# Linear attention and a quantised feed-forward layer: two products of a head's high rows become one, and the rounding moves to ScalarE

### Which function is being tuned?

```python
q, k, v = split(layernorm(x) @ qkv_w.T + qkv_b)        # 16 heads of 32
q = relu(q) + 1e-6 ; k = relu(k) + 1e-6
kv = cumsum(einsum('bhld,bhle->bhlde', k, v), axis=2)
num = einsum('bhld,bhlde->bhle', q, kv)
den = maximum(einsum('bhld,bhld->bhl', q, cumsum(k, axis=2))[..., None], 1e-6)
x = x + (num / den) @ out_w.T + out_b
x2 = layernorm(x)
x_scale = maximum(abs(x2).max() / 127, 1e-5)           # one scale for the whole tensor
x_int8 = clip(round(x2 / x_scale), -128, 127)
x = x + (x_int8 @ weight_int8.T) * x_scale * weight_scale.T + bias
```

### Which lines change?

- The two float16 halves of the values stand side by side in one buffer, 2 x 33 columns for each head.
- For seven of the eight heads of a half, one product of 66 columns takes the high scores with both halves of the values. Its first 33 columns go to the head's place in the bank, its last 33 to a place 264 columns further on. The eighth head keeps three products.
- ScalarE copies the second part of the seven heads, and the eighth head, from PSUM to a new buffer `num`, VectorE adds the first part of the seven to it, and the multiplication by the inverse denominator is in two pieces that read `num`.
- The next chunk's `outputs` waits for that addition, no longer for the multiplication.
- In the second phase ScalarE writes the scaled tile as int16, and VectorE only copies it to bfloat16. ScalarE reads the scales in place, and the copy of them in front of each round is gone.
- The lists of the last chunks are in another order on all four engines.

```diff
-            v_hi = buf(one, "v_hi", [P, 2, GROUP, HEADS, VW], F16)
-            v_lo = buf(one, "v_lo", [P, 2, GROUP, HEADS, VW], F16)
+            v_halves = buf(one, "v_halves", [P, 2, GROUP, HEADS, 2, VW], F16)
+            v_hi, v_lo = v_halves[:, :, :, :, 0, :], v_halves[:, :, :, :, 1, :]
...
+            o_st = bank("o_st", [P, 3, 512])
+            o, st = o_st[:, 0:2, :], o_st[:, 2, :]
+            o_flat = o_st[:, :, :].rearrange("p a n -> p (a n)")
+            o_parts = [o_flat[:, a * 512:a * 512 + 2 * HB * VW].rearrange("p (s h w) -> p s h w", s=2, w=VW) for a in range(2)]
...
                     if half == 0:
                         if c > 0:
-                            pe.wait_ge(attn_ready, upto(c - 1))
+                            pe.wait_ge(num_ready, upto(c - 1))
...
                     for n in range(HB):
                         h = half * HB + n
-                        for am, vp in ((am_hi, v_hi), (am_hi, v_lo), (am_lo, v_hi)):
-                            mm = pe.matmul(o[:, half, n * VW:(n + 1) * VW], am[:, c % 2, h // HG, h % HG, :],
-                                           vp[:, par, c % GROUP, h, :], start=clear,
-                                           stop=(n == HB - 1 and am is am_lo), skip_group_check=True)
-                            clear = False
+                        high, low = am_hi[:, c % 2, h // HG, h % HG, :], am_lo[:, c % 2, h // HG, h % HG, :]
+                        dst = o[:, half, n * VW:(n + 1) * VW]
+                        if n < APART:
+                            pe.matmul(o_parts[half][:, :, n, :], high, v_halves[:, par, c % GROUP, h, :, :],
+                                      start=clear, stop=False, skip_group_check=True)
+                        else:
+                            pe.matmul(dst, high, v_hi[:, par, c % GROUP, h, :], start=False, stop=False, skip_group_check=True)
+                            pe.matmul(dst, high, v_lo[:, par, c % GROUP, h, :], start=False, stop=False, skip_group_check=True)
+                        mm = pe.matmul(dst, low, v_hi[:, par, c % GROUP, h, :], start=False, stop=(n == HB - 1), skip_group_check=True)
+                        clear = False
                     mm.then_inc(o_ready, 1)
...
+                def copy_low(c):
...
+                    if c > 0:
+                        act.wait_ge(attn_ready, upto(c - 1))
+                    act.wait_ge(o_ready, upto(c, 2))
+                    act.activation(num[:, :, :, :], o[:, :, APART * VW:(APART + HB) * VW].rearrange("p a (h w) -> p a h w", w=VW)[:, :, :, 0:D],
+                                   ACT.Copy).then_inc(low_copied, 1)
...
-                    dve.wait_ge(o_ready, upto(c, 2))
+                    dve.wait_ge(low_copied, upto(c))
...
+                    dve.tensor_tensor(num[:, :, 1:HB, :], o[:, :, 0:APART * VW].rearrange("p a (h w) -> p a h w", w=VW)[:, :, :, 0:D],
+                                      num[:, :, 1:HB, :], ALU.add).then_inc(num_ready, 1)
...
-                    dve.tensor_tensor(attn[:, :, :].rearrange("p (a h) d -> p a h d", a=2),
-                                      o[:, :, 0:HB * VW].rearrange("p a (h w) -> p a h w", w=VW)[:, :, :, 0:D],
-                                      rden[:, :, :].unsqueeze(3).to_broadcast([P, 2, HB, D]), ALU.mult).then_inc(attn_ready, 1)
+                    rows = attn[:, :, :].rearrange("p (a h) d -> p a h d", a=2)
+                    dve.tensor_tensor(rows[:, :, APART:HB, :], num[:, :, 0:1, :],
+                                      rden[:, :, APART:HB].unsqueeze(3).to_broadcast([P, 2, 1, D]), ALU.mult)
+                    dve.wait_ge(num_ready, upto(c))
+                    dve.tensor_tensor(rows[:, :, 0:APART, :], num[:, :, 1:HB, :],
+                                      rden[:, :, 0:APART].unsqueeze(3).to_broadcast([P, 2, APART, D]), ALU.mult).then_inc(attn_ready, 1)
...
-            u = buf(two, "u", [P, DEEP, E])
+            u = buf(two, "u", [P, DEEP, E], I16)
...
-                    own = affine[:, 0] if first else cur
+                    own = affine[:, i]
...
-                    dve.tensor_scalar(xq[:, t % DEEP, :], u[:, t % DEEP, :], ROUND_MAGIC, ROUND_MAGIC, ALU.add, ALU.subtract
-                                      ).then_inc(xq_ready, 1)
+                    dve.tensor_copy(xq[:, t % DEEP, :], u[:, t % DEEP, :]).then_inc(xq_ready, 1)
```

More of the change, by code:

```diff
@@ L16 @@
 I32 = mybir.dt.int32
+I16 = mybir.dt.int16
 P = 128
@@ L26 @@
 EXPONENT_BITS = 0x7F800000
-ROUND_MAGIC = 12582912.0
 def build(nc, x, qkv_wt, qkv_b, qk_b, out_wt, out_b, ffn_wt, ffn_scale, ffn_bias, out):
@@ L60, in build @@
     HB = HEADS // 2
+    APART = HB - 1
     AHEAD = 2 * GROUP
@@ L176, in build @@
         attn_ready = sem("attn_ready")
+        low_copied = sem("low_copied")
+        num_ready = sem("num_ready")
         st_ready = sem("st_ready")
@@ L278, in build @@
             attn = buf(one, "attn", [P, HEADS, D])
+            num = buf(one, "num", [P, 2, HB, D])
             at_hi = buf(one, "at_hi", [P, EC, P], F16)
@@ L288, in build @@
             sc = bank("sc", [P, 2, HG, CHUNK])
-            o = bank("o", [P, 2, 512])
-            st = bank("st", [P, 512])
+            o_st = bank("o_st", [P, 3, 512])
+            o, st = o_st[:, 0:2, :], o_st[:, 2, :]
+            o_flat = o_st[:, :, :].rearrange("p a n -> p (a n)")
+            o_parts = [o_flat[:, a * 512:a * 512 + 2 * HB * VW].rearrange("p (s h w) -> p s h w", s=2, w=VW) for a in range(2)]
             misc = bank("misc", [P, 512])
@@ L526, in _ @@
                 mask(N - 4, 0)
+                mask(N - 4, 1)
+                add_bias(N - 4)
+                mask(N - 4, 2)
                 split_qk(N // GROUP - 1, 0)
                 split_values(N - 3)
-                add_bias(N - 4)
+                add_bias(N - 3)
                 split_qk(N // GROUP - 1, 1)
-                mask(N - 4, 1)
-                mask_state(N - 5)
-                mask(N - 4, 2)
                 mask(N - 4, 3)
                 split_qk(N // GROUP - 1, 2)
+                mask_state(N - 5)
                 mask(N - 3, 0)
+                add_bias(N - 2)
+                split_qk(N // GROUP - 1, 3)
                 split_state(N - 5)
-                split_qk(N // GROUP - 1, 3)
                 mask(N - 3, 1)
-                add_bias(N - 3)
                 mask_state(N - 4)
                 mask(N - 3, 2)
-                split_values(N - 2)
-                add_bias(N - 2)
                 split_state(N - 4)
                 mask(N - 3, 3)
+                split_values(N - 2)
+                split_values(N - 1)
+                mask_state(N - 3)
                 mask(N - 2, 0)
                 mask(N - 2, 1)
-                split_values(N - 1)
                 mask(N - 2, 2)
-                mask_state(N - 3)
+                split_state(N - 3)
                 mask(N - 2, 3)
-                split_state(N - 3)
+                mask_state(N - 2)
                 mask(N - 1, 0)
-                mask_state(N - 2)
+                split_state(N - 2)
                 mask(N - 1, 1)
-                split_state(N - 2)
                 mask(N - 1, 2)
@@ L729, in keys_values @@
                         for n, (kp, vp) in enumerate(terms):
-                            mm = pe.matmul(st[:, i * 4 * VW:(i + 1) * 4 * VW], kn[:, kp, g, :],
-                                           vp[:, par, c % GROUP, 4 * g:4 * g + 4, :].rearrange("p h w -> p (h w)"),
+                            mm = pe.matmul(st[:, i * 4 * VW:(i + 1) * 4 * VW].rearrange("p (h w) -> p h w", w=VW), kn[:, kp, g, :],
+                                           vp[:, par, c % GROUP, 4 * g:4 * g + 4, :],
                                            start=(i == 0 and n == 0), stop=(i == 1 and n == len(terms) - 1), skip_group_check=True)
@@ L817, in _ @@
                     scores(n + 1, 1)
+                keys_values(N - 6, 1)
+                transpose_attn(N - 7)
                 scores(N - 5, 2)
-                keys_values(N - 6, 1)
                 project_v(N // GROUP - 2, 1)
-                transpose_attn(N - 7)
-                scores(N - 5, 3)
-                transpose_x(N - 1)
                 outputs(N - 6, 0)
                 outputs(N - 6, 1)
+                transpose_x(N - 1)
+                project_out(N - 7)
+                scores(N - 5, 3)
                 transpose_keys(N - 5)
@@ L829, in _ @@
                 scores(N - 4, 1)
-                project_out(N - 7)
+                project_qk(N // GROUP - 1, 1)
+                project_qk(N // GROUP - 1, 2)
                 outputs(N - 5, 0)
-                project_qk(N // GROUP - 1, 1)
-                transpose_attn(N - 6)
[L834 to L839, removed]
+                keys_values(N - 5, 0)
+                scores(N - 4, 2)
+                scores(N - 4, 3)
+                outputs(N - 5, 1)
+                project_qk(N // GROUP - 1, 3)
+                scores(N - 3, 0)
+                transpose_attn(N - 6)
```

(128 more changed lines are left out.)

### What does the profiler show before the change?

How to read it: one execution, slowest core, us unless ns; L and a number is a source line. 1 busy time by engine, 2 the same in 40 slices (tenths; PEclk the granted TensorE clock), 3 DMA queues, 4 the chain that set the end, 5 groups by cost and what they waited for, 6 DMA issues and landing times. The chain is left out here.

```text
span 1106.5 us, 30806 instructions
## 1 busy us (share of the span) xinstructions
PE 1068.3 (97%) x11591; PEld 789.6 (71%) x11604; DVE 805.3 (73%) x1540; ACT 701.1 (63%) x1258; POOL 875.0 (79%) x1087
## 2 busy tenths in 40 slices
PE   5899999999999999999999999999999999986998
PEld 3677777777778777777778777877777777762443
DVE  6687676777776777677677677667767766687887
ACT  6666656666566656656666666565665566635996
POOL 3387887788887888888778877778888878883999
PEclk9999999999999999999999999999999999997999
DMA  7223333333333333333333333333333333243994
GB/s 266 61 56 97 97 87 97 87 81 86 94 87 90 85 90 94 97 89 86 96 78 90 87 92 85 90 87 90 97 97 87 87 87 87 49 127 119 366 354 189
DMA packets 74982, 120.80 MB, mean 109 GB/s; under 512 B 16465, under 2 KB 16977, under 8 KB 74834
## 3 DMA queue, kind: packets, MB, share of 16 engines
q1 hardware_dynamic: 74304, 118.29, 36.5%
q10 hardware_dynamic: 530, 0.54, 0.2%
HBM read 36.97 MB, written 31.46 MB: 62 GB/s over the span
## 5 line engine op out<-in xcount | busy, mean ns | idle before, releaser
L598 PE MATMUL unit<-xt_hi,w_hi 128*128 128x256 f16 x1000 | 273.6, 274 | 4.8 <-ACT relu L925 1.9
L598 PE MATMUL unit<-xt_hi,w_lo 128*128 128x256 f16 x1000 | 273.7, 274 | 0.0
L598 PE MATMUL unit<-xt_lo,w_hi 128*128 128x256 f16 x1000 | 273.7, 274 | 0.0
L925 ACT ACTIVATE relu<-unit,qk_bias_scaled 128x256 f32<-128x256 f32 x250 | 117.8, 471 | 178.6 <-PE unit L598 175.6
L1232 DVE SCALAR_TENSOR_TENSOR x_ring<-sc,x_ring 128x512 f16<-128x512 f32 x256 | 175.3, 686 | 52.6 <-ACT x_ring L967 49.0
L441 POOL TENSOR_TENSOR qk_lo<-f_t,qk_hi 128x512 f16<-128x512 f32 x128 | 148.7, 1163 | 52.1 <-ACT qk_hi L944 52.1
L967 ACT ACTIVATE x_ring<-sc 128x512 f16<-128x512 f32 x256 | 148.1, 591 | 63.4 <-PE sc L647 63.4
L458 POOL TENSOR_SCALAR_AFFINE_SELECT x_ring<-x_ring 128x512 f16<-128x512 f16 x256 | 164.3, 642 | 25.5 <-DVE x_ring L1232 24.7
L460 POOL TENSOR_SCALAR_AFFINE_SELECT x_ring<-x_ring 128x512 f16<-128x512 f16 x256 | 168.4, 658 | 0.0
L598 PEld LDWEIGHTS unit<-xt_hi,w_hi 128*128 128x128 f16 x1000 | 98.0, 98 | 24.5 <-ACT relu L925 2.9
L598 PEld LDWEIGHTS unit<-xt_lo,w_hi 128*128 128x128 f16 x1000 | 98.1, 98 | 16.9
(11 more groups left out here) (210 smaller groups left out, 2750.6 us busy)
## 6 DMA issues: line engine op xcount, KB each, us to landing
stack<-qk_hi SPq DMA_DIRECT2D x504, 64.0 KB, 2.0
xs<-x SPq DMA_DIRECT2D x64, 256.0 KB, 2.7
stack<-qk_lo SPq DMA_DIRECT2D x256, 64.0 KB, 2.0
out<-res SPq DMA_DIRECT2D x64, 256.0 KB, 3.6
x_spill<-xs SPq DMA_DIRECT2D x56, 256.0 KB, 2.2
x_ring<-x_spill SPq DMA_DIRECT2D x56, 256.0 KB, 4.4
stack<-qkv_wt SPq DMA_DIRECT2D x6, 512.0 KB, 8.2
x_ring<-out_wt SPq DMA_DIRECT2D x1, 1024.0 KB, 12.1
```

The source lines that it names most:

```text
L598: mm = pe.matmul(dst[:, 0:GT], wp[:, k, f:f + P], xp[:, g % 2, k, :], start=(n == 0), stop=(n == len(terms) - 1))
L925: act.activation(relu[:, i % 4, :], src[:, 0:GT], ACT.Relu, bias=qk_bias_scaled[:, f:f + 1]).then_inc(qk_done, 1)
```

### How fast was the old version?

| what | value |
|---|---|
| median of three runs | 1107.83 us (1107.23 to 1109.25) |
| the profiled execution's own time | 1108.21 us |
| span of the profiled execution | 1106.5 us |
| TensorE busy | 1068.3 us, 97% of the span |
| TensorE weight loads | 789.6 us, 71% |
| VectorE busy | 805.3 us, 73% |
| ScalarE busy | 701.1 us, 63% |
| GpSimd busy | 875.0 us, 79% |
| granted TensorE clock, mean | 0.994 of full speed |

### What was predicted before the run?

The prediction took TensorE to bound the first phase, and TensorE and GpSimd to be full in the second. Its sum was 1107.8 - 18.6 + 1.2 + 1.3 = 1091.7 us; it predicted 1091 us, range 1085 to 1098.

### Did it help?

The edit saved 1.7% of the run time.

The changed kernel takes 1089.41 us in the median (1088.52 to 1090.29, four runs), the kernel before 1108.12 us beside it (1107.23 to 1109.25). The ratio is 0.983, with a 95% interval of 0.981 to 0.985: 18.7 us faster, where 1091 us were predicted.

A forecast was written before the change was run, and what follows sets the result against it.

The forecast's parts named there:

- the saving of the products: First phase, TensorE: merging two of three products for 14 of 16 heads in 64 chunks was to save 18.6 us.
- the loss at the end of the phase: End of first phase: 1.2 us of saving written off for the last four chunks, 1.3 us added for the longer chain.
- the gain of the second phase: Second phase: nothing was counted for the changed rounding on VectorE, 637 ns a tile.
- TensorE binds the first phase, and the merged product shortens its list: First phase: TensorE busy 199.91 of 200.00 us from 200 to 400 us, so shortening its list should shorten the phase.
- A head falls from 76.2 to 55.4 ns, 18.6 us in all: First phase, TensorE: a 66-column product estimated at 30 ns, a head down to 55.4 ns, 896 heads giving 18.6 us.
- The copy and the longer VectorE work cost the loop nothing: First-phase loop: a 591 ns ScalarE copy and about 0.7 us more VectorE work per chunk were to find room.
- the feared wait of TensorE: First phase, way to slower: TensorE waits 0.5 us in each of 64 chunks, 32 us, ending about 1121 us; slower 0.07.
- the 14 that were taken for the room: First-phase loop: a chunk was taken as 14 us, with room in the engines for the added copy and VectorE work.
- At the end of the phase 2.5 us are lost against the full saving: End of first phase, TensorE busy 15.01 of 20 us: 1.2 us of saving written off, 1.3 us added for the chain.
- what the new order of the lists does: Last chunks of the first phase: their new order was counted as nothing.
- The second phase gains nothing, because TensorE and GpSimd are full and VectorE's rounding is not the limit: Second phase: TensorE at 19.89 and GpSimd at 20.00 of 20 us, VectorE's rounding 637 ns a tile; nothing counted.
- the 30 + 25.4 ns that were estimated: First phase, TensorE: per head, one merged 66-column product at 30 ns plus one 33-column product at 25.4 ns, 55.4 ns.

### Why the forecast of the time was right, and where its steps were not

The forecast was 1091 us, and 1089.41 us were measured. The main cause is the merged product: it shortened the loop by 13.6 us of the 19.6 us by which the profiled execution is shorter. The int16 rounding gave another 7.5 us in the second phase, the start differed by 1.3 us, and the last chunks gave 2.8 us back. The forecast had the main cause, but its sum held because errors offset each other: the saving of the products was counted 2.8 us too high, the loss at the end of the phase one to two us too low, and the gain of the second phase not at all. That they met within 2 us is luck: with the float32 rounding put back alone, and so without the second phase's gain, the kernel took 1096.64 us.

- **TensorE binds the first phase, and the merged product shortens its list.** Right, and it is the larger part of the gain. From chunk 2 to chunk 57 the kernel before takes 15.10 us a chunk and the changed one 14.86, 13.6 us in 55 chunks. With the 66 columns again as two products of 33, and everything else of the change kept, a chunk takes 15.12 us and the kernel 1106.17 us.
- **A head falls from 76.2 to 55.4 ns, 18.6 us in all.** The term was too large. The trace after shows 58 ns a head, and the loop gained 0.247 us a chunk, which is 15.8 us for 64. The price of a narrow product was read rightly: before, 24 products of 33 columns took 0.61 us, 25.4 ns each, while six of 132 took 57 ns each. The Trainium skill, "TensorE: Matmul & The Clock Gate", section "Back-to-back issue gap", gives about 25 ns as the floor for a product of up to 64 columns; this trace agrees, with 25.4 ns.
- **The copy and the longer VectorE work cost the loop nothing.** Right, though the work was estimated at half of what it is. It was forecast at 0.7 us more than 692 ns a chunk on VectorE, and 2096 ns against 692 were measured, 1.4 us more. With two products of 33 columns again and copy, addition and changed waits kept, the loop was 0.01 us a chunk slower than before, so the feared wait of TensorE, 0.5 us a chunk, did not come. A chunk of the loop lasts 15.1 us, not the 14 that were taken for the room.
- **At the end of the phase 2.5 us are lost against the full saving.** Too little. From chunk 57 to the end of the phase the profile after shows 2.8 us more than before, where the loop's 0.247 us for each of the six chunks still to come would have made it 1.5 us less: a loss of some 4.3 us, and of 3.3 to 4.3 us over the four executions with the same lists and products (an estimate). VectorE is full there, 19.76 us of 20 from 960 to 980 us, against 16.60 before from 980 to 1000 us. With the last four chunks put back to the three products, from chunk 57 to the end took 73.5 us, against 74.4 to 75.4 with the change's way and 72.7 before. So the longer way of a chunk has a part in it; what the new order of the lists does, which the forecast counted as nothing, stays open.
- **The second phase gains nothing, because TensorE and GpSimd are full and VectorE's rounding is not the limit.** This step failed. The second phase fell from 105.5 to 98.0 us, 1.42 to 1.30 us a tile. With the float32 rounding put back alone the kernel took 1096.64 us, and the phase 105.6 us. TensorE's 19.89 us of 20 were no sign of a limit. Its timeline from the last of a tile's five products of 512 columns to the first turn of the next tile, before and after:

```profile
1039.41 0.38 PE L1689 MATMUL acc<-fb_parts,one_row 128*128 128x512 bf16 x1
...
1039.74 0.40 PE L1674 MATMUL tp<-ident_bf,xq 128*128 128x128 bf16 x4
```

```profile
1040.26 0.38 PE L1722 MATMUL acc<-fb_parts,one_row 128*128 128x512 bf16 x1
...
1040.47 0.39 PE L1707 MATMUL tp<-ident_bf,xq 128*128 128x128 bf16 x4
```

Before, 0.33 us lie between the two starts, and 0.21 after. So TensorE stood still for 0.12 us of each tile, which is the whole difference of a tile, though its records, whose ends are modelled, leave almost no gap. GpSimd's 20.00 were a limit, but not by GpSimd's own work, as its additions from 1020 to 1060 us show, before and after:

```profile
L1657 POOL TENSOR_TENSOR res<-y,x_ring 128x512 f32<-128x512 f32 x29 | 41.2, 1459 | 0.0
```

```profile
L1690 POOL TENSOR_TENSOR res<-y,x_ring 128x512 f32<-128x512 f32 x32 | 40.7, 1273 | 0.9
```

An addition takes 1.46 us beside VectorE's float32 rounding and 1.27 beside the int16 copy; the last ones of the phase, with no rounding left, take 1.26. The records overlap a little, so that one starts every 1.42 us. The rounding takes 0.65 us beside the full addition and 0.42 beside half of it. The transfers were not the limit: they moved 371 GB/s before and 391 after, at a share of 1.01 and 1.04.

What set the 1.42 us was thus the two engines together. With the float32 rounding and one more tile of slack in VectorE's order nothing changed (1097.22 us): the rounding began earlier, took 0.90 us, and still ended 0.32 us after the start of an addition. With GpSimd's addition on half the columns the tile fell to 1.30 us with the float32 rounding still there. The int16 copy takes 0.34 us and leaves GpSimd room to run at 1.27 us an addition. What sets the 1.30 us was not tried: TensorE's starts leave no gap there, and ScalarE is busy for 19.91 of 20 us.

The Trainium skill, "SBUF — State Buffer", section "Who interferes with whom", says that VectorE and GpSimd share a pair of ports which one of them holds for a whole instruction, and that copies and additions of a constant on VectorE can take it where their operands allow it. The traces agree that the two hold each other up. They do not show a strict one after the other: 1.26 us for an addition and 0.42 for a rounding would make 1.68 us a tile, and 1.42 were measured. That the ports are the cause is not shown by any run here, nor why the int16 copy costs the additions so much less.

### What carries over to other kernels?

A product of few columns can cost far more than its columns: here 33 columns took 25.4 ns and 132 took 57. Where the distance between starts does not shrink with the columns, put two products with the same weights side by side, and let engines that have time add the halves. Engines that look full may be waiting or holding each other up: look at the distance between starts, and at what one instruction of each takes where the other rests, before counting their full shares as limits. A time that comes out as forecast is no proof of the sum; fixed points along the program show which term made it.

### What did the runs show that was not expected?

- A clearing on GpSimd of 3.51 us held a VectorE instruction on 64 columns up for 3.23 us, until the clearing ended; without it the same instruction takes 0.22 us.
- VectorE's multiplication of 448 columns with both inputs in SBUF takes 1113 ns on the average and 0.62 us at the end of the phase, where GpSimd rests. The same engine's addition of 448 columns, with one input in PSUM and one in SBUF, takes 561 ns on the average and 0.56 us there. The last chunk of the changed kernel, after GpSimd's last instruction of the phase:

```profile
978.83 0.56 DVE L1311 TENSOR_TENSOR num<-o_st,num 128x448 f32<-128x448 f32 x1
...
979.44 0.62 DVE L1321 TENSOR_TENSOR attn<-num,rden 128x448 f32<-128x448 f32 x1
```

- A pair of products, 66 and 33 columns wide, takes 58 ns from start to start, 2.6 ns more than the 30 + 25.4 ns that were estimated.
